# Stages of a four-stage hybrid layer without barriers between them, the first steps of each stage placed among the last steps of the one before

**Profiler page.** The page is one execution under the profiler, slowest core; times in us unless marked ns, Lnnn a source line. Parts: engine busy times, 40 slices in busy tenths (PEclk is TensorE's granted clock), DMA queues, the critical chain, the costliest instruction groups (busy, mean ns, idle before and its releaser), DMA issues. The chain is left out here.

```text
span 1001.6 us, 21459 instructions
## 1 busy us (share of the span) xinstructions
PE 896.5 (90%) x7942; PEld 732.8 (73%) x7942; DVE 827.9 (83%) x1402; ACT 542.2 (54%) x900; POOL 561.7 (56%) x755
## 2 busy tenths in 40 slices
PE   3799999999999758999999966998965799999998
PEld 2678878887887646988988962554533689889897
DVE  5577877777776459999999866999974899999986
ACT  2477677767766444444444338676823444444432
POOL 4436545421120067777777533678765777777763
PEclk9999999999999769999999997999987999999999
DMA  9100000000000000000000000000000000000000
GB/s 290 55 2 2 3 2 3 2 2 3 2 3 2 1 1 1 1 1 1 1 1 1 1 1 0 1 0 1 1 0 1 1 23 20 18 22 16 23 22 32
DMA packets 14629, 14.13 MB, mean 14 GB/s; under 512 B 2499, under 2 KB 14273, under 8 KB 14529
## 3 DMA queue, kind: packets, MB, share of 16 engines
q1 hardware_dynamic: 14528, 12.79, 4.1%
HBM read 8.59 MB, written 4.19 MB: 13 GB/s over the span
## 5 line engine op out<-in xcount | busy, mean ns | idle before, releaser
L257 PE MATMUL psum<-guT_hi,f_hi 128*128 128x512 f32 (+1 forms) x384 | 156.9, 409 | 13.9 <-DVE f_lo L1218 13.9
L405 POOL TENSOR_TENSOR f_y<-f_in,f_inv 128x960 f32<-128x960 f32 (+2 forms) x72 | 118.6, 1647 | 57.5 <-DVE f_inv L1251 57.5
L258 PE MATMUL psum<-guT_lo,f_hi 128*128 128x512 f32 (+1 forms) x384 | 146.6, 382 | 0.0
L259 PE MATMUL psum<-guT_hi,f_lo 128*128 128x512 f32 (+1 forms) x384 | 145.7, 379 | 0.0
L413 POOL TENSOR_TENSOR f_q<-f_q,f_s 128x960 f32<-128x960 f32 (+2 forms) x72 | 118.8, 1650 | 5.5 <-DVE f_q L1267 5.5
L668 ACT ACTIVATE f_hi<-psum 128x1024 fp32r<-128x1024 f32 x56 | 57.6, 1029 | 88.6 <-PE psum L912 88.6
L648 ACT ACTIVATE f_in<-xres,f_small 128x256 f32<-128x256 f32 x64 | 38.7, 604 | 117.5 <-POOL f_small L389 117.5
L1386 DVE TENSOR_REDUCE a_max<-psum 128x4 f32<-128x512 f32 x128 | 84.8, 685 | 18.6 <-PE psum L1057 18.6
L257 PEld LDWEIGHTS psum<-guT_hi,f_hi 128*128 128x128 f32 x384 | 73.4, 191 | 36.1 <-DVE f_lo L1218 26.5
L757 ACT ACTIVATE a_E<-a_E 128x512 f32<-128x512 f32 x128 | 77.1, 628 | 39.1 <-DVE a_E L1395 38.6
L765 ACT ACTIVATE a_PT<-psum 128x512 f32<-128x512 f32 x128 | 72.6, 592 | 40.1 <-PE psum L1078 40.0
(11 more groups left out here) (212 smaller groups left out, 2622.9 us busy)
## 6 DMA issues: line engine op xcount, KB each, us to landing
xres<-in_L_attn_a_x_dram SPq DMA_DIRECT2D x8, 512.0 KB, 6.4
out_dram<-xres SPq DMA_DIRECT2D x32, 128.0 KB, 1.7
dn_nat<-in_L_ffn_w_down_dram SPq DMA_DIRECT2D x1, 704.0 KB, 9.7
gu_nat<-in_L_ffn_w_gate_dram SPq DMA_DIRECT2D x1, 640.0 KB, 7.0
gu_nat<-in_L_ffn_w_up_dram SPq DMA_DIRECT2D x1, 640.0 KB, 7.9
aq_nat<-in_L_attn_a_Wq_dram SPq DMA_DIRECT2D x1, 256.0 KB, 3.8
ak_nat<-in_L_attn_a_Wk_dram SPq DMA_DIRECT2D x1, 256.0 KB, 4.4
av_nat<-in_L_attn_a_Wv_dram SPq DMA_DIRECT2D x1, 256.0 KB, 4.6
```

The source lines that it names most:

```text
L257: pe.matmul(dst, lhs[0], rhs[0], start=first, stop=False)
L258: pe.matmul(dst, lhs[0], rhs[1], start=False, stop=False)
L259: return pe.matmul(dst, lhs[1], rhs[0], start=False, stop=last)
L405: pool.tensor_tensor(blocks(f_y[g % 2][:, c]), blocks(f_in[g % 2][:, c]), per_block(f_inv[:, b], b.stop - b.start), ALU.mult).then_inc(F[" ...
```

**Starting point.**

| | before |
|---|---|
| median of 3 | 999.4 us |
| the profiled execution, its span | 1003.39 us, 1001.6 us |
| PE (TensorE) busy | 896.5 us (90%) |
| DVE (VectorE) busy | 827.9 us (83%) |
| POOL (GpSimd) busy | 561.7 us (56%) |
| ACT (ScalarE) busy | 542.2 us (54%) |

**Reference program.**

```python
x = x + attn_a(layernorm(x), Wq, Wk, Wv, Wo, ...)    # sliding window of 64 keys, 16 heads of 16
x = x + ffn(layernorm(x), w_gate, w_up, w_down)
x = x + attn_b(layernorm(x), time_decay, mixes, Wk, Wv, Wr, Wo, ln_g, ln_b)
x = x + ffn(layernorm(x), w_gate, w_up, w_down)

def ffn(x, w_gate, w_up, w_down):                     # w_gate, w_up (704, 256), w_down (256, 704)
    h = silu(fp4_linear(x, w_gate)) * fp4_linear(x, w_up)
    return fp4_linear(h, w_down)                      # both sides to blockwise fp4 (16) and back
def attn_b(x, ...):                                   # the mixer
    x = layernorm(x) * ln_g + ln_b
    last_x = x shifted by one position
    k, v, r = (x * mix_j + last_x * (1 - mix_j)) @ W_j.T      # for each of the three
    den_t = den_{t-1} * td + exp(k_t);  num_t = num_{t-1} * td + exp(k_t) * v_t   # scan over 1024 positions
    return (sigmoid(r) * num / (den + 1e-8)) @ Wo.T
```

**Change tried.**

`layer_done` and every wait on it go. Each wait that it stood for is written where the operand is first used (a bank, the residual of one tile, a weight). The loop bodies become functions, `step(s)` and `mix_step(s)`, and each engine calls the first steps of a stage between the last steps of the stage that ends, at places of its own. `m_rs` and `m_shift` get two buffers, and 448 unused columns (`m_rest`) are put behind the mixer's buffers.

```diff
-        m_rs = sb("m_rs", [P, TPC], F32, sm)
-        m_shift = sb("m_shift", [P, TPC], F32, sm)
+        m_rs = sb("m_rs", [P, 2, TPC], F32, sm)
+        m_shift = sb("m_shift", [P, 2, TPC], F32, sm)
...
+        m_rest = sb("m_rest", [P, 448], F32, sm)
...
-        layer_done = sem("layer_done")
...
# each engine, attention to the first FFN stage
+                if s in (36, 37, 38, 39, 40, 41, 42):
+                    ffn(s - 36)
...
# PE, first FFN stage to mixer and mixer to second FFN stage (so on every engine, other places)
-            for s in range(NCH + 6):
+            def mix_step(s):
...
-            pe.wait_ge(layer_done, 3)
-            ffn_pe(pe, 1)
+            mixer_at = (38, 38, 38, 38, 40)
+            for s in range(7, NT + 11):
+                ffn(s)
+                for k, at in enumerate(mixer_at):
+                    if s == at:
+                        mix_step(k)
+            ffn = ffn_pe(pe, 1)
+            ffn_at = (13, 13, 13, 13, 13)
+            for s in range(len(mixer_at), NCH + 6):
+                mix_step(s)
+                for k, at in enumerate(ffn_at):
+                    if s == at:
+                        ffn(k)
+            for s in range(len(ffn_at), NT + 11):
+                ffn(s)
# POOL
+            mixer_at = (35, 36, 37, 40)
+            ffn_at = (10, 10, 10, 11, 12, 12)
# ACT
+            mixer_at = (38, 38, 38, 38, 40)
+            ffn_at = (11, 11, 11, 12, 12, 13)
# DVE
+            mixer_at = (33, 35, 36, 40)
+            ffn_at = (8, 9, 11, 12, 12)
# waits in place of the barriers: PE, FFN turn and gate_up
+                if g == -AHEAD:
+                    if layer == 0:
+                        pe.wait_ge(A["sub"], NQ * NT)
+                    else:
+                        for c in range(DC):
+                            pe.wait_ge(MC["dd"][c], NCH)
...
+                if n == 0 and layer == 0:
+                    if part == "A":
+                        pe.wait_ge(A["pev"], NQ * NT)
+                        pe.wait_ge(wt_lo, lows(len(turns)))
+                        pe.wait_ge(dup, 1)
+                    elif part == "C":
+                        pe.wait_ge(A["res"], NT)
...
# PE, mixer turn, project and project_out
+                if n == 0:
+                    pe.wait_ge(F["h"], NT)
...
+                if n == 0:
+                    pe.wait_ge(F["q"], joint(0, NT - 1))
+                    pe.wait_ge(F["lo2"], NT)
...
+                if n == 0:
+                    pe.wait_ge(F["res"], NT)
# DVE, FFN stats and mixer gather
+                if layer == 0:
+                    dve.wait_ge(A["res"], n % TPB * B + n // TPB + 1)
+                    if n == 0:
+                        dve.wait_ge(wt_tr, len(turns))
+                else:
+                    dve.wait_ge(MH["res"][n % TPC // 2], n // TPC + 1)
...
+                dve.wait_ge(F["res"], TPC * (n + 1))
```

More of the change, by code:

```diff
@@ L379, in rstd @@
                     return
+                if n == 0 and layer == 0:
+                    pool.wait_ge(A["vcopy"], 2 * NT)
                 pool.wait_ge(F["stat"], 2 * (base + n + 1))
@@ L414, in scale_back, with step @@
                                    per_block(f_s[g % 2][:, b], b.stop - b.start), ALU.mult).then_inc(F["z"], 1)
-            for s in range(NT + 11):
+            def step(s):
                 scale_back(s - 9)
@@ L421, in ffn_pool @@
                 divide(s - 7)
+            return step
         @block.gpsimd
@@ L537, in piece_scale_back @@
                 pool.tensor_tensor(blocks(w), blocks(w), per_block(q_am[:, b], n // FP4_BLOCK), ALU.mult).then_inc(Q["w"], 1)
+            ffn = ffn_pool(pool, 0)
             for s in range(NT + 11):
@@ L549, in _ @@
                 shift(s - 1, s - 5)
-            pool.wait_ge(layer_done, 1)
-            ffn_pool(pool, 0)
-            pool.wait_ge(layer_done, 2)
+                if s in (36, 37, 38, 39, 40, 41, 42):
+                    ffn(s - 36)
             def rstd(n):
@@ L556, in rstd @@
                     return
+                if n == 0:
+                    pool.wait_ge(A["res"], NT)
+                    pool.wait_ge(onem_done, 4)
+                    pool.wait_ge(w_in["vectors"], 16 * 6)
                 pool.wait_ge(M["stat"], 2 * (n + 1))
-                wait(pool, M["xn"], 2 * n)
+                wait(pool, M["xn"], 2 * (n - 1))
                 wait(pool, M["shift"], n)
@@ L563, in rstd @@
                 pool.wait_ge(M["var"], n + 1)
-                pool.tensor_tensor(m_rs[:, :], m_ve[:, :], minus_half[:, :].broadcast_to([P, TPC]), ALU.pow).then_inc(M["rstd"], 1)
+                pool.tensor_tensor(m_rs[:, n % 2, :], m_ve[:, :], minus_half[:, :].broadcast_to([P, TPC]), ALU.pow).then_inc(M["rstd"], 1)
             def shift(n):
@@ L570, in shift @@
                 pool.wait_ge(M["mean"], n + 1)
-                pool.tensor_tensor(m_shift[:, :], m_nm[:, :], m_rs[:, :], ALU.mult).then_inc(M["shift"], 1)
+                pool.tensor_tensor(m_shift[:, n % 2, :], m_nm[:, :], m_rs[:, n % 2, :], ALU.mult).then_inc(M["shift"], 1)
             def first_column(n):
@@ L634, in _ @@
                 weigh_value(s - 4, 0)
-            pool.wait_ge(layer_done, 3)
-            ffn_pool(pool, 1)
+            mixer_at = (35, 36, 37, 40)
[4 more added lines that the diff above has]
+                        mix_step(k)
+            ffn = ffn_pool(pool, 1)
+            ffn_at = (10, 10, 10, 11, 12, 12)
[6 more added lines that the diff above has]
+                ffn(s)
         def ffn_act(act, layer):
@@ L645, in normalise @@
                 g = n - AHEAD
+                if n == 0 and layer == 0:
+                    act.wait_ge(wt_tr, len(turns))
                 act.wait_ge(F["shift"], base + n + 1)
@@ L654, in magnitude @@
                 c = cols_of(g)
+                if g == -AHEAD and layer == 0:
+                    act.wait_ge(A["sub"], NQ * NT)
                 act.wait_ge(F["y"], joint(layer, g))
@@ L775, in out_hi @@
                                ACT.Copy).then_inc(A["ahi"], 1)
+            ffn = ffn_act(act, 0)
             for s in range(NT + 11):
@@ L795, in _ @@
                     act.activation(td[:, :], bvec[:, 0, :], ACT.Exp).then_inc(td_done, 1)
-            act.wait_ge(layer_done, 1)
-            ffn_act(act, 0)
-            act.wait_ge(layer_done, 2)
+                if s in (36, 37, 38, 39, 40, 41, 42):
+                    ffn(s - 36)
             def normalise(n, h):
@@ L802, in normalise @@
                     return
+                if n == 0:
+                    act.wait_ge(A["res"], NT)
+                    act.wait_ge(onem_done, 4)
                 act.wait_ge(M["shift"], n + 1)
@@ L807, in normalise @@
                     m = act.activation(m_xn[:, i, :], xt((n * TPC + i) * D), ACT.Identity,
-                                       bias=m_shift[:, i:i + 1], scale=m_rs[:, i:i + 1])
+                                       bias=m_shift[:, n % 2, i:i + 1], scale=m_rs[:, n % 2, i:i + 1])
                 m.then_inc(M["xn"], 1)
@@ L892, in _ @@
                 old(s - 3, 2, 0)
-            act.wait_ge(layer_done, 3)
-            ffn_act(act, 1)
+            mixer_at = (38, 38, 38, 38, 40)
+            for s in range(7, NT + 11):
+                ffn(s)
+                for k, at in enumerate(mixer_at):
+                    if s == at:
+                        mix_step(k)
+            ffn = ffn_act(act, 1)
+            ffn_at = (11, 11, 11, 12, 12, 13)
+            for s in range(len(mixer_at), NCH + 6):
+                mix_step(s)
+                for k, at in enumerate(ffn_at):
+                    if s == at:
+                        ffn(k)
+            for s in range(len(ffn_at), NT + 11):
+                ffn(s)
         def ffn_pe(pe, layer):
@@ L918, in gate_up @@
                 g = n - AHEAD
+                if n == 0 and layer == 0:
+                    if part == "A":
[4 more added lines that the diff above has]
+                        pe.wait_ge(A["res"], NT)
+                if n == 0 and layer == 1:
+                    if part == "C":
+                        pe.wait_ge(MH["oc"][0], NCH)
+                    else:
+                        for name in ("mixk", "mixr", "cur", "z"):
+                            pe.wait_ge(MC[name]["AB".index(part)], NCH // 2 if name == "z" else NCH)
                 if part == "A":
@@ L934, in down @@
                 pe.wait_ge(F["lo2"], base + g + 1)
+                if g == 0 and layer == 1:
+                    pe.wait_ge(MH["oc"][1], NCH)
                 wait(pe, F["res"], base + g)
@@ L1119, in project_out @@
                 m.then_inc(A["o"], 1)
+            ffn = ffn_pe(pe, 0)
             for s in range(NT + 11):
@@ L1137, in _ @@
                 turn_out(s - 9)
-            pe.wait_ge(layer_done, 1)
-            ffn_pe(pe, 0)
-            pe.wait_ge(layer_done, 2)
+                if s in (36, 37, 38, 39, 40, 41, 42):
+                    ffn(s - 36)
             def turn(n, c):
@@ L1426, in residual @@
```

(18 more changed lines are left out.)

**After the run.** The kernel now needs 1.5% less time.

The changed kernel takes 984.2 us (median of 4 runs, 983.4 to 986.7) against 999.5 us before: the ratio is 0.985, with a 95% interval of 0.983 to 0.987. That is 15.3 us faster where 36 were forecast. The profiled execution of the changed kernel took 984.8 us, near its median, but that of the kernel before took 1003.4 us, 4 above its median: shifts between these two traces add up to 18.6 us and are read with that in mind.

What follows compares the result with a forecast made beforehand. TensorE was taken to pace the FFN stages, VectorE the mixer, and nothing the stretch right behind each barrier. Hiding those chains gave 10 + 13 + 13 = 36 us off, so 964 us, range 951 to 976.

Steps and rivals of the forecast that it cites:

- The chain behind a barrier: Behind each barrier: small steps (statistics, power, normalise, quantise, transpose) run with TensorE idle at half clock; 11.0 us before second FFN.
- The old stage's tail: Last steps of the ending stage: cost only some semaphore waits per step and perhaps 1 us on VectorE.
- the border of FFN and mixer: First FFN to mixer: 14 us, nearly all hidden, as residuals are old and banks 4 and 5 free early; 13 us off.
- Attention to FFN: Attention to first FFN: the chain goes and first gate matmuls fill a few microseconds of the drain; 13 us off.
- the ramps behind the first gate matmul: Start of the FFN stages, behind the first gate matmul: claimed to stay as they are.
- Mixer to FFN: Mixer to second FFN: 11.0 us of chain done in the mixer's drain, transpose, copies and first wait exposed; 10 us off.
- the 1 us that the forecast named: In the mixer, which VectorE bounds: perhaps 1 us of cost where VectorE takes the FFN's statistics.
- The other side: In-order engines hold back the old tail three times: nothing saved, some 4 us of stalls, 1003 us; chance of slower 0.04.

**Why the forecast had the direction right and the size wrong.**

**The sum.** The forecast was 964 us, 36 us off: 13 at the border of attention and FFN, 13 at that of FFN and mixer, 10 at that of mixer and FFN. Measured were 984.2 us, 15.3 off, outside the range of 951 to 976. With the interleaving undone at one border at a time (below: with that border apart) the kernel took 989.4, 988.9 and 990.4 us, so the borders give 5.1, 4.7 and 6.1 us. All three terms were too large, by 7.9, 8.3 and 3.9, and no other loss is needed for the difference.

**The main cause.** The first steps of a stage, put among the last steps of the one before, hold up those last steps, and most of what the hidden chains give goes into that: the last residual of the old stage starts 7.8, 13.0 and 5.6 us later. Each engine takes its stream in order, so an inserted step that waits also stops every instruction behind it. The largest hold that was found is that of five ScalarE copies of the mixer: with them moved behind the FFN's last copies the kernel took 977.5 us, 6.8 us less.

**The chain behind a barrier: right.** The forecast said that some 11 to 14 us behind each barrier are a chain of small steps with TensorE idle, and that these could be done inside the old stage. They are: with the border of attention apart, the first silu (ScalarE's first work on the FFN's gate matmuls) comes 16.3 us after the start of the last attention residual (348.1 to 364.4), and interleaved 4.1 us (355.9 to 360.0), so 12.2 us of it go.

**The old stage's tail: the step that failed.** The forecast took the tail to be undisturbed but for some waits and perhaps 1 us. The last residual of the old stage came 7.8, 13.0 and 5.6 us later than in the kernel with only that border apart. By the distance from the last residual to a first step of the new stage the chains give 12, 18 and 11 us, so between half and three quarters of that is taken back, by this reckoning. That the interleaving delays the tail is shown at all three borders. How it does so is shown by an experiment for the hold of the next paragraph, and elsewhere read from the traces. A late last residual is also not in itself the loss: with that hold gone it is still some 8 us late at the border of FFN and mixer, though the border then gives most of its term.

**The largest single hold is shown by an experiment.** At the border of FFN and mixer, ScalarE had four `m_old` copies and one `m_z` copy of the mixer's first chunk ahead of the FFN's last `f_hi` copies (each takes the high part of a transposed FFN tile out of PSUM). They waited for the mixer's transpose, and tile 30's `f_hi` ran 5.3 us after its own transpose was done; VectorE sat idle for 6.25 us and TensorE for 4.74. With those five small copies alone moved behind the FFN's last `f_hi` copy, the kernel took 977.5 us, 6.8 us less (5.8 from the first FFN residual on by the traces). With that, this border gives 11.4 us against the 13 forecast: 988.9 with it apart, 977.5 (9.8 by the traces). The forecast's reason, that the first chunk's residuals are old and its banks come free early, says only when data are ready, not when a stream gets to them. Part of what this border gives is the clock, which the forecast did not count: the mixer's first eight key matmuls took 3.70 us in the changed kernel, and 6.13 with the border apart.

**Attention to FFN: the price stands in the drain and in the ramp.** The forecast counted 13 us: the 11 of the chain, which leaves some 2 us for gate matmuls that fill the drain. It said that the ramps behind the first gate matmul stay as they are. The first gate matmul came 7.5 us earlier than with this border apart (359.2 to 351.7), but from it to the first silu it took 8.3 us instead of 5.2, so 4.4 us are left. With the FFN step that holds the first gate matmul behind attention's last output projection instead, the first gate matmul came 3.3 us later, but the kernel took 985.4 us, only 1.1 more. So that step's place is worth at most 1 to 2 us, near the forecast's 2, and the rest of the term is what was too large. Inside the drain the step held the output projection (it started at 354.4, and at 349.8 without it), and the next FFN step stands behind attention's last residual. The start of the first matmul was the wrong event to count by.

**Mixer to FFN: the gain as forecast, a hold left out.** From the start of the mixer's last output projection to the first gate matmul it took 8.7 us instead of 18.8, so 10.2 us went, and 10 were forecast. But VectorE came from the mixer's first receptance projection to its last reciprocals 0.8 us later, about the 1 us that the forecast named and did not subtract, the output projection started 13.9 us after those reciprocals instead of 11.2, and the first silu came 0.7 us later behind the first gate matmul. Most of that 2.7 us is an FFN step on VectorE, which waited 1.45 us for GpSimd ahead of the mixer's last scans, and put them 2.3 us late. With that step moved behind the scans on VectorE alone, the scans ran at once, but GpSimd then stopped for 4.1 us at its own FFN step ahead of the product that the output projection reads, which started 14.2 us after the reciprocals (983.1 us, within the noise of 984.2). So moving VectorE's step alone did not bring it back; moving GpSimd's too was not run.

**What stays open.** At the border of attention, its own last tile is 3.6 us late on VectorE (344.3 to 347.9) before the first FFN transpose; by which engine was not isolated, nor how much of the loss is the lower clock at which the early gate matmuls ran (0.50 in 350 to 355).

**The other side.** The forecast named the right danger, that in-order streams hold back the old tail three times, but made it a rare case that cancels everything. It was the ordinary case, and took back more than half of what the chains gave. The Trainium skill, page "Perfetto Trace Analysis", section "Optimization Strategy", says that a kernel with several regimes may gain from interleaving them. These runs agree, 984.2 us against 999.5, with the tail's delay to be set against it.

**What to carry to other kernels.**

When the first steps of a stage are put among the last steps of another, subtract what they do to the tail: for every engine, look at what the inserted instruction waits for, and at which tail instruction stands behind it. Insert work that is ready, and split a step so that the part that waits stands behind the tail's last link (five copies moved on one engine: 6.8 us). Before moving a step on one engine, look at whether another engine's stream reaches a wait for that same step: if so, it only takes over the wait (4.1 us on GpSimd). Measure a gain by an event that later work hangs on, not by the first matmul that starts early.

**What the runs showed of the hardware that was not expected.**

The granted TensorE clock in 10 to 30 us of the execution differed between executions of the same early code. In windows of 10 us it was 0.75 and 0.50 in the changed kernel, and 1.00 and 1.00 in the one with the copies moved. The latter's first attention residual came 1.8 us earlier (53.6 against 55.4) and its first FFN residual 2.0 us (386.8 against 388.8), though the code up to there is the same. So two traces are better compared from an event behind such a stretch, and a difference of 2 us between two single executions can come from this alone.

A hold can cost more than its own length where the clock falls after it. Behind the 4.74 us of idle TensorE at 585 to 590, the granted clock was 0.50 in 590 to 595, the lower of its two levels (1.2 GHz). The down matmuls of tile 30 took 0.41 us each there, where those of tile 29 had taken 0.28:

```profile
582.88 0.28 PE L259 MATMUL psum<-dnT_lo,f_hi 128*128 128x256 f32 x1
...
591.02 0.41 PE L259 MATMUL psum<-dnT_lo,f_hi 128*128 128x256 f32 x1
```

From the first start to the last, tile 30's 17 down matmuls took 3.6 us. In the kernel with the copies moved they took 2.0 us, in a window with a granted clock of 1.00 (2.4 GHz). So by estimate 1.6 of the 6.8 us that the hold cost are the clock's.
